# Token transposes ahead of gate i, and waits for low parts at the first product that reads them

**Profile.** One profiled execution on the slowest core, in us unless ns is written; L12 is line 12 of the kernel. 1 busy time (PEld: TensorE's weight loads), 2 busy tenths in 40 slices (PEclk: granted clock), 3 DMA queues, 4 the chain that ended last, 5 costly groups with the idle time before them and its releaser, 6 DMA issues.

```text
span 579.1 us, 13689 instructions
## 1 busy us (share of the span) xinstructions
PE 554.8 (96%) x4616; PEld 536.3 (93%) x4616; DVE 401.0 (69%) x1014; ACT 348.8 (60%) x870; POOL 361.5 (62%) x497
## 2 busy tenths in 40 slices
PE   6999999999988999999999999999999999999992
PEld 3799999989988999999999999999999999999992
DVE  5899999996675666656665666667656576565763
ACT  3767677778357555555665655567565556567550
POOL 4788876675366444444676666667676666768353
PEclk9999999999999999999999999999999999999998
DMA  8555445432433222222214322334333333333244
GB/s 280 159 177 189 126 130 145 135 105 85 137 108 121 65 65 67 83 78 81 79 39 145 92 92 92 95 104 137 112 104 93 92 101 110 101 98 87 63 111 145
DMA packets 58514, 64.10 MB, mean 111 GB/s; under 512 B 5408, under 2 KB 49736, under 8 KB 58448
## 3 DMA queue, kind: packets, MB, share of 16 engines
q1 hardware_dynamic: 58448, 63.26, 36.0%
HBM read 46.44 MB, written 16.81 MB: 109 GB/s over the span
## 4 chain that ended last, share of the span: by engine, by line
PE 72%; POOL 10%; DVE 8%; ACT 4%; issue 3%; DMA 1%; POOLq 0%; DVEq 0%; SPq 0%; ACTq 0%
PE psF L1473 14%; PE psI L1473 14%; PE psG L1473 13%; PE psR L1436 7%; PE psW L1527 7%; POOL hin L656 4%; PE psC L1462 4%; PE psO L1462 3%; PE psT L1508 2%; POOL rstdA L649 2%; DVE hin L1057 2%; ACT hin L815 2%; DVE pre L1009 1%; POOL hsl L665 1%; PE psW L1391 1%
## 5 line engine op out<-in xcount | busy, mean ns | idle before, releaser
L665 POOL TENSOR_TENSOR hsl<-hs,hsh 128x512 fp32r<-128x512 f32 x32 | 41.5, 1296 | 78.5 <-DVE state L1201 41.6
L1189 DVE SCALAR_TENSOR_TENSOR lo<-psT,cb1T,hi 128x256 fp32r<-128x256 f32 x60 | 26.3, 479 | 66.3 <-ACT hi L873 66.3
L656 POOL TENSOR_TENSOR hin<-hin,uvec 128x256 f32<-128x256 f32 x64 | 48.9, 785 | 27.5 <-ACT hin L815 27.5
L1436 PE MATMUL psR<-hs,AT 128*128 128x128 f32 x432 | 62.7, 277 | 2.9 <-ACT hs L832 1.7
L1436 PEld LDWEIGHTS psR<-hs,AT 128*128 128x128 f32 x432 | 54.9, 191 | 4.7 <-ACT hs L832 2.9
L928 ACT ACTIVATE psF<-psF,biasT 128x256 f32<-128x256 f32 x64 | 26.0, 445 | 40.3 <-PE psF L1473 40.3
L1097 DVE TENSOR_TENSOR pre<-psR,state 128x256 f32<-128x256 f32 x44 | 18.6, 423 | 44.4 <-PE psR L1436 44.4
L699 POOL TENSOR_TENSOR zn<-zn,tA 128x512 f32<-128x512 f32 x32 | 41.2, 1288 | 12.4 <-ACT zn L846 12.4
L846 ACT ACTIVATE zn<-state,nmA,rstdA 128x256 f32<-128x256 f32 x64 | 35.0, 594 | 20.0 <-POOL nmA L689 20.0
L1057 DVE SCALAR_TENSOR_TENSOR hin<-xin,mvA,uvec 128x256 f32<-128x256 f32 x56 | 43.0, 806 | 1.7
L712 POOL TENSOR_TENSOR wx<-wx,uvec 128x512 f32<-128x512 f32 x24 | 31.1, 1295 | 18.1 <-DVE state L1201 18.1
(11 more groups left out here) (356 smaller groups left out, 2370.0 us busy)
## 6 DMA issues: line engine op xcount, KB each, us to landing
h_park<-hin SPq DMA_DIRECT2D x32, 256.0 KB, 2.2
hin<-h_park SPq DMA_DIRECT2D x64, 128.0 KB
xin<-in_L_attn_x_dram SPq DMA_DIRECT2D x64, 128.0 KB
tA<-rows_d SPq DMA_DIRECT2D x32, 256.0 KB, 4.5
out_dram<-state SPq DMA_DIRECT2D x64, 128.0 KB
xin<-in_L_attn_x_dram SPq DMA_DIRECT2D x28, 256.0 KB, 2.9
tW<-rows_d SPq DMA_DIRECT2D x32, 128.0 KB, 4.2
tG<-rows_d SPq DMA_DIRECT2D x24, 128.0 KB, 4.2
```

What stands on the lines that cost most here:

```text
L656: pool.tensor_tensor(h, h, sa, ALU.add).then_inc(a_h, 1)
L665: pool.tensor_tensor(pair_of(hsl[:, j], t), pair_of(hs, 2 * p % 4), pair_of(hsh[:, j], t).bitcast(f32), ALU.subtract).then_inc(s_hsl, 1)
L1436: ins = pe.matmul(ps, AT[:, k, m * P:(m + 1) * P], hs[:, k, :, (t - 1) % 4, :], start=(k == 0 and (separate or m == 0)), stop=(k == H - 1 ...
```

**Old kernel.**

| | before |
|---|---|
| time, median of 3 runs | 581.48 us (580.12 to 581.96) |
| the profiled execution's own time | 581.03 us |
| its span in the profile | 579.1 us |
| granted TensorE clock, mean | 0.996 |
| TensorE products, busy | 554.8 us (96% of the span) |
| TensorE weight loads, busy | 536.3 us (93%) |
| VectorE busy | 401.0 us (69%) |
| ScalarE busy | 348.8 us (60%) |
| GpSimd busy | 361.5 us (62%) |

**Reference program.**

```python
# x: (8, 1024, 256) float32; sa, ca, ga, sb, cb, gb come from silu(c) @ wmod, one row of 256 per batch
h = _layernorm(x) * (1 + ca) + sa
xb = einsum("bsd,ed->sbe", h, B)
def step(h, xb_t):                      # recurrence over the sequence
    h = tanh(h @ A.T + xb_t)
    return h, h @ C.T
x = x + ga * (_layernorm(scan(step, xb) + h_in) * gamma + beta)      # h_in: the normalised h above

h = _layernorm(x) * (1 + cb) + sb
def step(c, xt):                        # over the 8 entries of the leading axis
    ft = sigmoid(xt @ wf.T + c @ uf.T + bf)
    it = sigmoid(xt @ wi.T + c @ ui.T + bi)
    gt = tanh(xt @ wc.T + c @ uc.T + bc)
    return ft * c + it * gt
x = x + gb * tanh(h @ wo.T + c_final @ uo.T + bo)
```

**Patch.** In unit2 the transposes of the next tile's tokens are issued ahead of gate i's products with x. The waits for the low parts (a_hl, s_hsl, s_lo, s_clo) move from the head of a group of products to the first product that reads a low part; split3 takes the wait as an argument, and so waits on it in each of the three gates. The wait of the transposes themselves for the low parts of the tile before stays.

```diff
--- before.py
+++ after.py
@@ -1383,8 +1383,9 @@
                         elif ref > back + 1:
                             pe.wait_ge(a_xb, v.lin(1, -1 - back))
                         pe.wait_ge(a_hT, v.lin(1, 1 - back))
-                        pe.wait_ge(a_hl, v.lin(1, 1 - back))
                     for n in range(first, end):
+                        if n == 1:
+                            pe.wait_ge(a_hl, v.lin(1, 1 - back))
                         m, k = n // (3 * H), n // 3 % H
                         w, h = ((whi, hmT_hi), (whi, hmT_lo), (wlo, hmT_hi))[n % 3]
                         ps = (psW, psO)[(ref - back) % 2]
@@ -1448,7 +1449,6 @@
                     pe.wait_ge(q_whi, len(EARLY))
                     pe.wait_ge(q_wlo, 2)
                 pe.wait_ge(s_hsh, 8 * T + 4 * j + 4)
-                pe.wait_ge(s_hsl, 8 * T + 4 * j + 4)
                 if c >= 2:
                     pe.wait_ge(s_z, c - 1)
                 ps = (psC, psO)[c % 2]
@@ -1459,17 +1459,22 @@
                     for k in range(H):
                         for h, w in ((hsh, whi), (hsh, wlo), (hsl, whi)):
                             n += 1
+                            if h is hsl and n == 3 and i == 0:
+                                pe.wait_ge(s_hsl, 8 * T + 4 * j + 4)
                             last = pe.matmul(ps[:, i * D:(i + 1) * D], h[:, j, k, b + i, :, :].rearrange("p t k -> p (t k)"), w["C"][:, k, :],
                                              start=(n == 1 and i == 0), stop=(n == 3 * H), skip_group_check=True)
                 if end == 2:
                     last.then_inc(s_C, 1)
 
-            def split3(ps, name, xhi, xlo, start, stop, at=0, columns=POS):
+            def split3(ps, name, xhi, xlo, start, stop, low, at=0, columns=POS):
+
                 n = 0
                 for m in range(H):
                     for k in range(H):
                         for w, xx in ((whi, xhi), (whi, xlo), (wlo, xhi)):
                             n += 1
+                            if n == 2:
+                                pe.wait_ge(*low)
                             last = pe.matmul(ps[:, at + m * columns:at + (m + 1) * columns],
                                              w[name][:, k, m * P:(m + 1) * P], xx[:, k, :],
                                              start=(start and n == 1), stop=(stop and n == 6 * H), skip_group_check=True)
@@ -1484,18 +1489,16 @@
                     pe.wait_ge(q_bias0, 1)
                 if i == 0:
                     pe.wait_ge(s_hi, 2 * n + 2)
-                    pe.wait_ge(s_lo, 2 * n + 2)
                 if n > 0:
                     pe.wait_ge((s_fc, s_c, s_g)[i], (n, n, 2 * n)[i])
-                last = split3((psF, psI, psG)[i], ("wf", "wi", "wc")[i], hi_at(n), lo_at(n), True, n % NB == 0)
+                last = split3((psF, psI, psG)[i], ("wf", "wi", "wc")[i], hi_at(n), lo_at(n), True, n % NB == 0, (s_lo, 2 * n + 2))
                 if n % NB == 0:
                     last.then_inc(s_gate[i], 1)
 
             def gate_c(n, i):
                 if i == 0:
                     pe.wait_ge(s_chi, n_chi(n - 1))
-                    pe.wait_ge(s_clo, n_chi(n - 1))
-                split3((psF, psI, psG)[i], ("uf", "ui", "uc")[i], chi[:, :, :], clo[:, :, :], False, True).then_inc(s_gate[i], 1)
+                split3((psF, psI, psG)[i], ("uf", "ui", "uc")[i], chi[:, :, :], clo[:, :, :], False, True, (s_clo, n_chi(n - 1))).then_inc(s_gate[i], 1)
 
             def tokens(m):
 
@@ -1524,6 +1527,8 @@
                     for k in range(H):
                         for h, w in ((hi_at(n), whi), (hi_at(n), wlo), (lo_at(n), whi)):
                             c += 1
+                            if c == 3 and j == 0:
+                                pe.wait_ge(s_lo, 2 * n + 2)
                             last = pe.matmul(ps[:, j * D:(j + 1) * D], h[:, k, j * P:(j + 1) * P], w["wo"][:, k, :],
                                              start=(n < HELD and c == 1 and j == 0), stop=(c == 3 * H), skip_group_check=True)
                 last.then_inc(s_W, 1)
@@ -1597,10 +1602,10 @@
                 if u == XL - 1:
                     tokens(0)
                     shift_columns()
+                if has(n, 0, NU - 1):
+                    tokens(n + 1)
                 if x:
                     gate_x(n, 1)
-                if has(n, 0, NU - 1):
-                    tokens(n + 1)
                 if has(n, NB, NU - NB) and n % NB == 0:
                     times_uo(n // NB - 1)
                 if x and n < HELD:
```

**Outcome.** Change in run time: -0.2%.

| | before | changed |
|---|---|---|
| time, median of 22 runs each | 580.85 us (579.82 to 583.06) | 579.81 us (578.72 to 581.39) |
| ratio of the times | 1 | 0.998, 95% interval 0.9971 to 0.9989 |
| the profiled execution's own time | 581.03 us | 579.31 us |
| its span | 579.1 us | 577.4 us |
| granted TensorE clock, mean | 0.996 | 0.994 |

The changed kernel is 1.04 us shorter. The instruction count falls by 47. All 47 are lone wait instructions of TensorE, 218 before and 171 now: where several waits stood at the head of a group, one of them was such an instruction, and now none is needed for it further on.

What follows compares the result with a forecast made beforehand. The prediction took TensorE's own issue time to set the end in the second pass. From 581.5 us it took 1.6 us for fewer switches and 1.0 us of the gf wait: 578.9 us, range 576.3 to 581.8.

Steps and rivals of the forecast that it cites:

- The likeliest case: Whole kernel: the changed kernel is faster by over 0.3%, chance 0.54.
- the case that had 0.36: Whole kernel: the changed kernel's time is within 0.3% of the time before, chance 0.36.
- 1.6 us for 20 fewer switches from float32 to split products: TensorE, second pass: step and transposes stand together, saving one change of product kind in 20 units, 0.08 us each: 1.6 us.
- about 1 us of the wait for gf: Second pass: transposes about 1.4 us earlier let VectorE reach gf earlier, saving about 1 of TensorE's 3.7 us wait.
- The price of nothing for the later waits: TensorE, second pass: moving the low-part waits later adds about five wait instructions a unit, priced at nothing.
- The way to the other side: Ten units behind the recurrence: transposes might each stand 0.4 us for xn, giving about 583 us; slower had chance 0.10.

**Why the range held and one term of the sum did not.**

The forecast was 578.9 us, a fall of 2.6 us, with 576.3 to 581.8 as its range; measured were 579.81 us, a fall of 1.04 us. The time lies in the range, but the range says little, as the 580.85 us of the kernel before lie in it too, and the fall was taken 2.5 times too large. That the time itself missed the forecast by only 0.9 us is partly luck: the sum started from 581.5 us, the median of three runs, where 22 runs gave 580.85. The likeliest case was named as faster by over 0.3%, with 0.54; the time fell by 0.2% (0.11 to 0.29), which is the case that had 0.36.

**The main cause of the measured outcome.** TensorE issues almost without a gap through the second pass (5.7 us of gaps in 421.8 us before), so moving work on it gives nothing there. Most of the 1.0 us comes from a few places late in that pass where it stood for gf, VectorE's product that frees gate f's PSUM bank. With the transposes ahead of gate i, the high part, the low part and all that VectorE does behind it come earlier, gf among it. The traces show it in two places. In the unit n = 24 ScalarE had stood 0.99 us for the transposes before it wrote the high part, and in n = 29 0.38 us; in the changed kernel it does not stand. The next gate f starts 0.53 us earlier after the first (n = 25) and 0.49 us after the second (n = 30), each against the unit before it. From n = 24 to n = 30 this gives 0.89 us, in both traces of the changed kernel and in all three of a kernel with only the transposes moved within 0.03 us. With only the waits moved there was no gain there, and the wait for gf stayed 3.7 us. With gf put ahead of the row statistics in three late units, and nothing moved on TensorE, the second pass was 1.3 us shorter.

**The term that failed: 1.6 us for 20 fewer switches from float32 to split products, at 0.08 us each.** It rested on the second product behind float32 work starting 0.20 us after the first, not 0.12. That is so in every trace, but the interval in front was not counted: the first product is shown 0.02 to 0.03 us behind the last float32 one instead of 0.11. Both intervals together are 0.23 us, two ordinary ones. From n = 0 to n = 24 the changed kernel, with all of the 20 switches saved there, lost 0.19 us instead of gaining 1.6. A kernel with the four transposes spread over gate i, so with 93 switches more than the changed one and 73 more than the kernel before, took 580.07 us against 580.50 of before, and not 5.8 us more. The Trainium skill, "Perfetto Trace Analysis", section "Tensor Engine Instruction (MATMUL, LD_WEIGHTS)", states that a product's start in the profile is the start of its operand's prefetch, and that its end is estimated from its size. The rows fit a start of that kind: the first product's record is 0.36 us long, those behind it 0.28, and the extra 0.08 lies at its beginning. No run here shows the prefetch itself.

**The term that held: about 1 us of the wait for gf.** The total wait fell from 3.7 to 2.5 us, but 0.39 us of that fell in the unit n = 0, where a new wait took its place (below). What counts are the 0.89 us that the starts gained from n = 24 to n = 30. With only the transposes moved the second pass was shorter by 0.9, 0.6 and 0.9 us in three traces.

**The price of nothing for the later waits.** It was right that they cost nothing, but not for the reason given: the lone wait instructions became fewer by 47 (218 to 171), not more by five a unit. With only the waits moved the time was that of before (ratio 1.0000, 0.9991 to 1.0009). One place was missed: in unit 8 the second projection stood for the low part of the recurrence's outputs. Let in on the high part first, its group was 0.23 us quicker, of which 0.10 us were left at n = 30 when only the waits were moved. The view of TensorE's waits had it only as 0.2 us ended by "issue", with no releaser named, so it looked like no wait for a low part.

**The way to the other side.** The forecast asked whether the normalised rows xn would be ready for the earlier transposes, with 2.7 us of room in a middle unit. The room there was kept (2.8 us). It was gone in one unit, n = 0, where the transposes stood 0.45 us for xn; this cost nothing, since TensorE stood for gf at the end of the same unit anyway, 1.25 us in place of 1.64. When gf was put first as well, which delays the statistics that xn needs, the wait for xn grew to 1.4 us in three units, n = 0 among them, and took back part of what gf gave.

**What stays open.** How far the device time follows the second pass. The time of the kernel with only the transposes moved was not shorter in two comparisons (1.0004 and 1.0001) and 0.18% shorter in the third, although all three traces have a shorter second pass; beside it in one of them the changed kernel was 0.9 us lower, where their traces differ by 0.2 us up to n = 30. The changed kernel gave 0.998 and 0.999 against before, and the kernel with gf first 0.9993 (0.9984 to 1.0002). Two stretches outside the second pass vary from trace to trace without regard to the kernel: the first projection starts between 145.6 and 146.9 us, and from the last product to the end of the span it is 10.5 to 11.6 us, 11.6 in the first trace with only the transposes moved. So one comparison's interval of 0.1% does not settle half a microsecond. How the 1.04 us divide between the two halves is told by the traces (up to n = 30, 0.7 us with the transposes alone and 0.1 with the waits alone, 0.9 with both), not by the times. Also open is why the changed kernel loses 0.19 us from n = 0 to n = 24, as the kernel with only the transposes moved does too.

**What to carry to other kernels.**

Where the engine that sets the end has no gaps, look for its few waits and ask what chain on another engine ends in each; moving the head of that chain forward is worth about the wait at most, here 0.9 us of the 2.1 us that stood behind n = 1. A wait that gets shorter is not yet a gain: ahead of n = 29 it fell by 0.21 us only because TensorE came later. Compare the starts of the product behind it. Do not price a change of kind between instructions from the one interval behind it: add the interval in front, or count over a whole period of the loop. And place a wait for an operand's second part at its first reader: it cost nothing here, and paid 0.23 us in the one place where the part was late.

**What the runs showed of the hardware.**

A change from float32 to split (fp32r) products cost TensorE nothing measurable: with 93 more of them than the changed kernel the second pass took the same 420.8 us. 256-column split products ran at two paces, about 0.113 and about 0.118 us from start to start, in stretches of tens of products at an unchanged granted clock of 1.00; in the changed kernel's product with wo, 303.61 to 304.97 us, twelve took 1.36 us, where in the kernel before the same twelve took 1.50 us including the 0.08 us of the first (304.74 to 306.24). The units were no shorter for it, as others of their groups went at the slower pace. What sets the pace was not found. The Trainium skill, "TensorE: Matmul & The Clock Gate", section "Back-to-back issue gap", gives 262 cycles at 2.4 GHz for 256 columns of an isolated product, an estimated 0.109 us; both paces measured here, with a weight load for each product, lie above that.
